# A depthwise convolution with computed taps: whole output tiles, seeded by ScalarE with the left tap and the bias

## The edit

A tile's whole output is one buffer of 2048 columns, three of them. ScalarE seeds all 8 rows with the left tap and the bias (the first column with the bias alone), one tile ahead. VectorE adds the three taps above for the lower four rows, and TensorE's sum, read from PSUM, to the upper four. A tile is stored by one transfer. GpSimd builds the diagonal matrices, in a ring of five. TensorE works tap by tap over both pairs of rows. Pooling writes its copy back in place, kept tiles are pooled at a place in the order of their own, and the small network has its sums over a group made by VectorE, its weights in two partition halves and its taps in three parts.

```diff
-OUT = 5
+OUT = 3
+LATE = 3
-        late = n + LAG if n % TPB < BUSY else max(n + LAG, n // TPB * TPB + TPB)
-        at[late] += [x for x in loads if x[0] != "again"]
+        for x in loads:
+            kind, b, m = x
+            if kind == "pass":
+                at[n + LAG if n % TPB < BUSY else n // TPB * TPB + TPB].append(x)
+            elif kind == "keep":
+                at[(b - 1) * TPB + min(S + m + LATE, TPB - 1)].append(x)
...
-        outs = sb("outs", [P, OUT * HF])
+        outs = sb("outs", [P, OUT * FREE])
-        mats = sb("mats", [P, 2, 3 * P])
+        mats = sb("mats", [P, MATS, P])
...
+            for gg in range(B * GPB):
+                b, g = gg // GPB, gg % GPB
+                gp.wait_ge(taps_set, TAPS_SET * b + (1 if g == 0 else TAPS_SET))
+                for j, k in enumerate(PE_TAPS):
...
+                    gp.affine_select(out=mats[:, m % MATS, :], in_=w.to_broadcast([P, P]),
+                                     compare_op=ALU.is_equal, fill=0.0, base=0, pattern=[[-1, P]],
+                                     channel_multiplier=1).then_inc(mats_built, 1)
...
-                act.activation(unused[:, :], slot(s), ACT.Copy, accum_out=sums[:, i:i + 1])\
+                act.activation(slot(s), slot(s), ACT.Copy, accum_out=sums[:, i // TPG, i % TPG:i % TPG + 1])\
...
+            def store(n):
+                act.wait_ge(done, n + 1)
+                i = n % TPG
+                act.dma_start(out_g[n // TPG][:, i * FREE:(i + 1) * FREE], out_buf(n)).then_inc(stored[n % OUT], 16)
...
+            def start(n):
...
+                act.wait_ge(landed[s], lands)
+                if n >= OUT:
+                    act.wait_ge(stored[n % OUT], 16 * (n // OUT))
+                if t == 0:
+                    act.wait_ge(taps_set, TAPS_SET * b + (1 if g == 0 else TAPS_SET))
+                o = out_buf(n)
+                act.activation(rows(o, 0, ROWS, 0, 1), bias_sb[:, g:g + 1].to_broadcast([P, ROWS]), ACT.Copy)
+                act.activation(rows(o, 0, ROWS, 1, W), rows(xt(n), 0, ROWS, 0, W - 1), ACT.Identity, scale=tap(n, 3),
+                               bias=bias_sb[:, g:g + 1]).then_inc(started, 1)
...
+                if not last_of_batch:
+                    start(n + 1)
+                for what in POOLS[n]:
                     pool(what)
+                if last_of_batch and n < NT - 1:
                     hidden(b + 1)
+                    store(n)
+                    set_taps(b + 1, 0)
+                    start(n + 1)
+                else:
+                    store(n)
...
                 if n >= 2:
-                    pe.wait_ge(moved, n - 1)
+                    pe.wait_ge(done, n - 1)
...
+                    taps_above(0, slots[:, lo:lo + 2 * W], (0,))
+                    taps_above(2, x_n[:, W:3 * W], (0,)).then_inc(first_tap_done, 1)
+                    taps_above(0, slots[:, lo:lo + 2 * W], (1, 2)).then_inc(edge_done, 1)
+                    taps_above(2, x_n[:, W:3 * W], (1, 2)).then_inc(ps_full, 1)
+                if i == TPB - 1 and n < NT - 1:
+                    net(b + 1)
...
                 dve.wait_ge(started, n + 1)
+                add_tap(ob[:, AF:], x_n[:, AF - W:FREE - W], n, 1).then_inc(b_tap1, 1)
+                dve.wait_ge(b_tap1, n + 1)
+                add_tap(rows(ob, RA, ROWS, 1, W), rows(x_n, RA - 1, ROWS - 1, 0, W - 1), n, 0).then_inc(b_tap0, 1)
                 dve.wait_ge(b_tap0, n + 1)
+                add_tap(rows(ob, RA, ROWS, 0, W - 1), rows(x_n, RA - 1, ROWS - 1, 1, W), n, 2)
                 if n % TPB == TPB - 1 and n < NT - 1:
+                    sum_groups(n // TPB + 1)
+                dve.wait_ge(ps_full, n + 1)
+                V.tensor_tensor(ob[:, 0:AF], ob[:, 0:AF], ps[:, :], ALU.add).then_inc(done, 1)
```

More of the change, by code:

```diff
@@ L26 @@
 FREE = ROWS * W
-HALF = ROWS // 2
-HF = HALF * W
+RA = 4
+AF = RA * W
+PE_TAPS = (1, 0, 2)
+MATS = 5
 NT = B * TPB
@@ L38 @@
 PASS = 8
-OUT = 5
+OUT = 3
 BUSY = TPB - LEAD
+BANK = 512
+HI = 64
+KH = GPB * TAPS // 2
+PARTS = ((0, TAPS), (TAPS, KH), (KH, GPB * TAPS))
 assert TPB % S == 0 and (OTHERS - LEAD) % PASS == 0 and PASS == 2 * LEAD
@@ L118, in conv_kernel @@
         slots = sb("slots", [P, S * FREE])
-        outs = sb("outs", [P, OUT * HF])
+        outs = sb("outs", [P, OUT * FREE])
         halo = sb("halo", [P, W])
-        mats = sb("mats", [P, 2, 3 * P])
-        eye = sb("eye", [P, P])
+        mats = sb("mats", [P, MATS, P])
         w1_sb = sb("w1_sb", [P, GPB, HID])
-        w2_sb = sb("w2_sb", [HID + 1, GPB * TAPS, P])
+        w2_sb = sb("w2_sb", [HI + HID + 1, KH, P])
         bias_sb = sb("bias_sb", [P, GPB])
-        sums = sb("sums", [P, TPB])
+        sums = sb("sums", [P, GPB, TPG])
+        group_sums = sb("group_sums", [P, GPB])
         taps = sb("taps", [P, 2, GPB * TAPS])
[L128 to L131, removed]
+        bn = sb("bn", [HI + HID, 8])
+        h_sb = sb("h_sb", [HI + HID + 1, 1])
         GAMMA, BETA, MEAN, VAR, ROOT, RSTD, VAR_EPS, SHIFT = (bn[:, i:i + 1] for i in range(8))
-        conv_ps = [ctx.enter_context(nc.psum_tensor(f"conv_ps{i}", [P, HF], F32)) for i in range(2)]
-        unused = ctx.enter_context(nc.psum_tensor("unused", [P, FREE], F32))
-        hid_ps, taps_ps = unused[:, FREE - 512:FREE - 256], unused[:, FREE - 256:FREE]
+        conv_ps = [ctx.enter_context(nc.psum_tensor(f"conv_ps{i}", [P, AF], F32)) for i in range(2)]
+        hid_ps = ctx.enter_context(nc.psum_tensor("hid_ps", [P, BANK], F32))
+        taps_ps = [ctx.enter_context(nc.psum_tensor(f"taps_ps{i}", [P, BANK], F32)) for i in range(3)]
         landed = [sem(f"landed{i}") for i in range(S)]
@@ L144, in conv_kernel @@
         cleared = sem("cleared")
-        eye_set = sem("eye_set")
+        ones_set = sem("ones_set")
         bn_set = sem("bn_set")
         pooled = sem("pooled")
+        summed = sem("summed")
         hid_full = sem("hid_full")
-        hid_summed = sem("hid_summed")
         h_set = sem("h_set")
@@ L153, in conv_kernel @@
         mats_built = sem("mats_built")
+        started = sem("started")
+        first_tap_done = sem("first_tap_done")
         edge_done = sem("edge_done")
         ps_full = sem("ps_full")
-        moved = sem("moved")
-        started = sem("started")
+        b_tap1 = sem("b_tap1")
         b_tap0 = sem("b_tap0")
-        b_tap2 = sem("b_tap2")
-        a_done = sem("a_done")
-        b_done = sem("b_done")
+        done = sem("done")
         def slot(s):
@@ L173, in rows, with out_buf @@
             return t.rearrange("p (r w) -> p r w", w=W)[:, lo:hi, c0:c1]
[L175 to L181, removed]
+        def out_buf(n):
+            return outs[:, n % OUT * FREE:(n % OUT + 1) * FREE]
         def tap(n, k):
@@ L189, in conv_load, with above @@
             return LANDS["keep", b, i] if i < KEEP else LANDS["again", b, i - KEEP]
+        def above(n):
+            if n % TPG == 0:
+                return halo[:, :]
+            return xt(n - 1)[:, (ROWS - 1) * W:] if n % TPB % S == 0 else None
         block = ctx.enter_context(nc.Block())
@@ L195, in freed @@
             def freed(m):
-                sp.wait_ge(b_done, m + 1)
-                sp.wait_ge(a_done, m + 1)
+                sp.wait_ge(done, m + 1)
                 if m % TPG < TPG - 1:
@@ L237, in load_halo @@
                 else:
-                    sp.wait_ge(cleared, 1)
+                    sp.wait_ge(cleared, 2)
                 sp.dma_start(halo[1:P:2, :], x_rows[g][0, P - 1]).then_inc(halo_in, 16)
@@ L244, in _ @@
                     sp.dma_start(w1_sb[:, :, :], w1).then_inc(const_in, 16)
[L245 to L248, removed]
+                    for j, lo in enumerate((0, HI)):
+                        sp.dma_start(w2_sb[lo:lo + HID, :, :], w2[j]).then_inc(const_in, 16)
+                        sp.dma_start(w2_sb[lo + HID:lo + HID + 1, :, :], b2[j]).then_inc(const_in, 16)
+                    sp.wait_ge(cleared, 2)
+                    for lo in (0, HI):
+                        for i, v in enumerate((gamma, beta, mean, var)):
+                            sp.dma_start(bn[lo:lo + HID, i:i + 1], v.rearrange("(r a) -> r a", a=1))\
+                              .then_inc(const_in, 16)
                     sp.dma_start(bias_sb[:, :], bias).then_inc(const_in, 16)
@@ L256, in _ @@
             for k in range(OUT):
-                sp.wait_ge(stored[k], 16 * len(range(k, 2 * NT, OUT)))
-        CONSTS = 16 * 8
+                sp.wait_ge(stored[k], 16 * len(range(k, NT, OUT)))
+        CONSTS = 16 * 14
+        TAPS_SET = 3
         @block.gpsimd
@@ L262, in _ @@
             gp.memset(halo[:, :], 0.0).then_inc(cleared, 1)
[L263 to L267, removed]
+            gp.memset(bn[:, :], 1.0).then_inc(cleared, 1)
+            gp.memset(h_sb[:, :], 1.0).then_inc(ones_set, 1)
+            for gg in range(B * GPB):
+                b, g = gg // GPB, gg % GPB
+                gp.wait_ge(taps_set, TAPS_SET * b + (1 if g == 0 else TAPS_SET))
```

(160 more changed lines are left out.)

## The program it belongs to

```python
pooled = x.mean(axis=(2, 3))
t = pooled @ w1.T
t = gamma * (t - running_mean) * jax.lax.rsqrt(running_var + EPS) + beta
t = jax.nn.relu(t)
wt = t @ w2.T + b2
wt = wt.reshape(b * DIM, 1, K, K) * jnp.tile(MASK, (b, 1, 1, 1))
out = jax.lax.conv_general_dilated(x.reshape(1, b * c, h, w), wt, window_strides=(1, 1),
    padding=((1, 1), (1, 1)), feature_group_count=b * DIM, ...)
out = out + jnp.tile(bias, (b,))[None, :, None, None]
```

## The kernel as it stood

| what | value |
|---|---|
| median of 3 runs | 1406.64 us (1406.13 to 1408.19) |
| profiled execution, time / span | 1410.62 us / 1408.0 us |
| TensorE, VectorE, ScalarE, GpSimd busy | 1091.9, 955.1, 820.1, 1.0 us |
| TensorE clock granted, mean | 0.956 of full speed |
| DMA moved | 521.83 MB, mean 371 GB/s |
| chain that ended last | DMA 65%, TensorE 13%, ScalarE 9%, VectorE 8% |
| VectorE multiply-add (L443), mean | 1277 ns, 768 times |
| ScalarE pooling of a tile (L277), mean | 1872 ns, 192 times |
| ScalarE seed (L327), PSUM move (L339), mean | 1238 ns, 1108 ns, 192 times each |

### One profiled run, no edit

One profiled execution on the slowest core, in us unless ns is written; L12 is line 12 of the kernel. 1 busy time (PEld: TensorE's weight loads), 2 busy tenths in 40 slices (PEclk: granted clock), 3 DMA queues, 4 the chain that ended last, 5 costly groups with the idle time before them and its releaser, 6 DMA issues.

```text
span 1408.0 us, 8421 instructions
## 1 busy us (share of the span) xinstructions
PE 1091.9 (78%) x2564; PEld 487.7 (35%) x2564; DVE 955.1 (68%) x813; ACT 820.1 (58%) x787; POOL 1.0 (0%) x8
## 2 busy tenths in 40 slices
PE   0004978877987987878798797887798699899998
PEld 0004433333433433333333433333343244444443
DVE  0001676666787576666788666666687768888998
ACT  6886787423587587633378587743357834443443
POOL 0000000000000000000000000000000000000000
PEclk9999998999999999999999899999999889999999
DMA  9998899999999899999999899999999979998555
GB/s 371 421 423 360 345 425 425 424 424 425 379 351 335 330 410 424 425 424 425 403 350 347 306 391 424 425 424 425 424 383 329 325 260 361 370 360 328 209 217 216
DMA packets 100686, 521.83 MB, mean 371 GB/s; under 512 B 11633, under 2 KB 12529, under 8 KB 61730
## 3 DMA queue, kind: packets, MB, share of 16 engines
q1 hardware_dynamic: 45346, 319.95, 58.9%
q10 hardware_dynamic: 55296, 201.35, 35.0%
HBM read 319.93 MB, written 201.33 MB: 370 GB/s over the span
## 4 chain that ended last, share of the span: by engine, by line
DMA 65%; PE 13%; ACT 9%; DVE 8%; issue 4%; SPq 1%; ACTq 0%; DVEq 0%
DMA out_dram<-outs 58%; PE conv_ps L353 12%; DVE outs L443 7%; DMA slots<-x_dram 7%; ACT unused L277 5%; ACT outs L327 3%; ACT outs L339 2%; SPq L232 1%; PE unused L353 1%; DVE mats L438 0%; ACTq L283 0%; DVEq L111 0%; ACT taps L301 0%; ACTq L276 0%; ACTq L338 0%
## 5 line engine op out<-in xcount | busy, mean ns | idle before, releaser
L353 PE MATMUL conv_ps<-slots,mats 128*128 128x510 f32 (+3 forms) x2328 | 1049.8, 607 | 139.3 <-ACT outs L339 138.9
L443 DVE SCALAR_TENSOR_TENSOR outs<-slots,taps,outs 128x1020 f32<-128x1020 f32 x768 | 947.0, 1277 | 304.9 <-ACT outs L327 298.2
L353 PEld LDWEIGHTS conv_ps<-slots,mats 128*128 128x128 f32 x2328 | 452.5, 199 | 725.4 <-issue 718.0
L327 ACT ACTIVATE outs<-slots,bias_sb,taps 128x1024 f32<-128x1024 f32 x192 | 237.7, 1238 | 302.8 <-DMA out_dram<-outs 284.8
L277 ACT ACTIVATE unused<-slots 128x2048 f32<-128x2048 f32 x192 | 359.4, 1872 | 38.4 <-DMA slots<-x_dram 30.4
L339 ACT ACTIVATE outs<-conv_ps,bias_sb 128x1024 f32<-128x1024 f32 x192 | 212.7, 1108 | 234.3 <-DMA out_dram<-outs 125.8
L353 PE MATMUL conv_ps<-eye 128*128 128x128 f32 x44 | 7.1, 340 | 123.5 <-ACT unused L277 123.5
L438 DVE TENSOR_SCALAR mats<-eye,taps 128x128 f32<-128x128 f32 x36 | 8.1, 281 | 127.3 <-ACT taps L301 127.3
L353 PEld LDWEIGHTS conv_ps<-eye 128*128 128x128 f32 x44 | 7.0, 254 | 123.4 <-issue 123.4
L353 PE MATMUL conv_ps<-halo,mats 128*128 128x255 f32 (+1 forms) x72 | 24.1, 483 | 25.2 <-DVE mats L438 25.2
L277 ACT ACTIVATION_READ_ACCUMULATOR unused<-slots 128x1 f32 x192 | 36.0, 187 | 0.0
(11 more groups left out here) (18 smaller groups left out, 3.5 us busy)
## 6 DMA issues: line engine op xcount, KB each, us to landing
slots<-x_dram SPq DMA_DIRECT2D x304, 1024.0 KB, 14.8
out_dram<-outs ACTq DMA_DIRECT2D x384, 512.0 KB, 8.3
halo<-x_dram SPq DMA_DIRECT2D x12, 64.0 KB, 8.4
w_sb<-w_dram SPq DMA_DIRECT2D x1, 288.0 KB
w_sb<-w_dram SPq DMA_DIRECT2D x1, 72.0 KB
w_sb<-b_dram SPq DMA_DIRECT2D x1, 6.0 KB
bn<-gamma_dram SPq DMA_DIRECT2D x1, 0.2 KB
bn<-beta_dram SPq DMA_DIRECT2D x1, 0.2 KB
```

Of the source, the lines that this page charges most:

```text
L327: act.activation(b_half(n), rows(xt(n), HALF - 1, ROWS - 1), ACT.Identity, scale=tap(n, 1), bias=bias_sb[:, g:g + 1]).then_inc(started, 1)
L353: return nc.tensor.matmul(out_ap, lhsT, rhs, start=start, stop=stop)
L443: return V.scalar_tensor_tensor(o, xr, tap(n, k), o, ALU.mult, ALU.add)
```

## Timing with the edit

Change in run time: -3.0%.

The changed kernel takes 1364.43 us (median of 4 runs, 1360.08 to 1370.35) beside 1406.83 us for the kernel before: ratio 0.970, 95% interval 0.9662 to 0.9738, 42 us less. The profiled execution took 1365.15 us, its span is 1363.3 us.

A forecast was written before the change was run, and what follows sets the result against it. The prediction took DMA to bound the first three batches and TensorE the last. It summed 128 us of start, three batches of 319 us and a last batch of 250 us to 1335 us, range 1298 to 1390.

The forecast's parts named there:

- this mechanism: First three batches: if engines alternate packets of both queues, stores get about a third; whole-tile stores double packet and share.
- pooling the kept tiles at one a tile: ScalarE's order of work: kept tiles pooled one a tile instead of in a crowd; no separate size given.
- The start: Time before the three batches' terms in the sum: keeps its 128 us.
- A batch: Each of the first three batches: about 340 us before the change, about 319 us after it.
- two thirds of the gap: First three batches: two thirds of the gap between about 340 us and 306 us at 425 GB/s should go.
- 5 us lost at each turn: Between batches: matrices and seed now wait for the taps one after another, costing some 5 us.
- The last batch: End of the kernel, where TensorE sets the pace: its work is unchanged, so about 250 us stays.
- TensorE's work and VectorE's time for a tile: TensorE's work left alone; VectorE exchanges one of four operations for a plain add of about the same length.
- The rival, slower by store latency: Stores under load take 14.8 us, three buffers give 7.4 us a tile, about 1445 us; any slower end 0.09.

## Looking back

### Why the prediction was right, and where its sizes and one of its steps were not

**Main cause of the 42 us.** DMA moves a tile in packets, one row of a partition each. Whole-tile stores have 8 KB packets where half-tile stores had 4 KB, against loads of 8 KB. In the kernel before, the DMA engines passed 7784 load packets and 7831 store packets in the same 200 us, in turns of one row each, so stores got a third of the bytes. Splitting the changed kernel's stores in two put it back to 1397.3 us (+33). Splitting the loads of the kernel before instead, which makes the packets equal from the other side, took that kernel to 1372.8 us (-33). The prediction named this mechanism (engines that alternate packets of both queues, so that a doubled packet raises the stores' share), and it held. The Trainium skill, "DMA: Bandwidth & Descriptors", section "Queues, rings and completion order", says that each DMA engine goes round the queues with work packet by packet. The nearly equal counts agree with the taking of turns. The same section of the Trainium skill has a packet hold about 9 to 17 descriptors; in this trace the turn passes after a single row, and the measurement decides here.

**Why a share matters when the rate doesn't change.** With loads waiting in depth, DMA moved 420 to 425 GB/s before and after. The share decides how long that depth lasts. A batch has a stock of loads that may go early. With a third of the rate for stores the stock is gone by about tile 33; from then on a load goes out only when a tile's slot comes free, one load for one store, and the kernel before moved 349 GB/s there (370 to 460 us: 15 loads for 30 half stores). With equal packets tiles are stored faster and the stock lasts longer: with the old pooling places (next paragraph) the first 32 tiles of a batch took 190 to 191 us instead of 231 to 232, the rest 111 to 114 instead of 92 to 95, and DMA stayed full. In the changed kernel itself the pause takes the early gain back (228 to 229 us for the first 32 tiles), so there the gain shows late: from tile 32 to the last 84.5 to 87.6 us, and in the last batch 257 instead of 269 us.

**The step that failed: pooling the kept tiles at one a tile.** The prediction counted it as a gain against a crowd of pooling at the batch's end. It was a cost: with the kept tiles pooled at their old places and all else as changed, the kernel took 1328.6 us, 36 us less. The new place comes before the load has landed: ScalarE waited 39.8 us for the first kept tile, and in order behind that wait stood the store and the next seed. The kernel before has no such wait: its ScalarE stood idle for 38.4 us in all ahead of 192 poolings, the changed kernel's for 150.2. The new place is one reason and the stores' new share the other: with the new places but 4 KB store packets the wait was 10 us, and in the kernel before with only its loads split it was 26. The prediction did not ask what its own larger share would do to the landing of the tiles to be pooled.

DMA ran at 424 GB/s through the pause, so no bytes were lost there, and one could take the pause to be free. But what moved in the pause (305 to 344 us) was 15.9 MB of loads and 0.65 MB of stores; that used up the stock at one go, and the rest of the batch (370 to 455 us) ran at 365 GB/s. With the old places that part (330 to 440 us) ran at 424. A pause with full queues is paid for later, when loads go out again only as slots come free. This account by a stock of loads fits the rates of all the kernels here; no run changed the stock alone.

**Sizes.** The start was put at 128 us, and the first seed comes at 134.5 (135.0 before). A batch was put at about 340 us before and 319 after, and measured 335 and 324. The prediction's own words (two thirds of the gap of 34 us gone, 5 us lost at each turn) give about 322, not 319, so part of the miss is in its sum. Two thirds of the gap to the 306 us of 130 MB at 425 GB/s were to close, and 38% did (10.9 of 28.8), with the pause as the reason: with the old pooling places, which cut it to 16 to 20 us, a batch took 311 to 314. The last batch was to keep 250 us; it took 269 before and 257 after, because its first 32 tiles also gained from the share (183 to 168 us; 186 with the changed kernel's stores split). These three, 6.5 + 15 + 7, are the 28 us between the 1335 us of the sum and the profiled 1363 us span; all were too low, so none hid another. No row shows the 128 us or the 250 us. The 5 us expected at each turn, where the next batch's taps are waited for, did not come: last seed to first seed takes 9.8 us, 9.7 to 10.0 before. TensorE's work and VectorE's time for a tile stayed as forecast (the plain add takes 1215 ns, a multiply-add 1281).

**The rival, slower by store latency.** In the prediction's way to end slower a whole store was to take a load's 14.8 us and the three buffers 7.4 us a tile. A whole store landed in 9.0 us: stores gained the share that loads lost, whose landing went to 23.8 us.

**Order, buffers and the work at the batches' turns together** are worth less than either: with 4 KB stores and the old pooling places, what remains of the change took 1387.8 us, ratio 0.987 (0.980 to 0.995), about 19 us less than the kernel before. They were not separated further.

### What to carry to other kernels

Where two DMA queues compete, look at the packets and not only at the rate: here, with work in both queues, the one with rows of half the size got half the bytes of the other, and a change of tile shape shifts that share without meaning to. Treat loads that may run early as a stock and spread it over the whole phase, since in these runs both too large a share for loads and a pause of the engines spent it early, and the phase then ended on single transfers. Before putting a wait on an in-order engine at an earlier place, find its load's place in the queue, and find it again after every change of the queues' share: the store and the seed behind the wait stop too.

### What the runs showed of the hardware that was not expected

With few transfers waiting, load packets took longer, and the DMA share stayed near 1 though the rate fell. In the changed kernel, 370 to 455 us (15 loads of 9.7 us, so one or two at a time), the loads' 15.55 MB took 53.5% of 16 engines' 85 us, 46.8 engine-us for a MB; in the kernel before, 150 to 350 us (54 loads of 20.2 us, five or six at a time), 66.6% of 200 us for 55.64 MB, 38.3. The stores took 38 and 39 in the same two stretches. So a share of 0.97 is no proof of full DMA. Why load packets are slower then was not tried.

The pause also lowered TensorE's granted clock, here by stretch through the pause and after it:

```profile
310.00:320.00 10.00, 5.64 (x14) 2.20 (x12) 0.12 (x1) 0.00 (x0) 0.00 (x0) 0.90 1.01 425
320.00:330.00 10.00, 0.00 (x0) 0.00 (x0) 0.00 (x0) 0.00 (x0) 0.00 (x0) 0.50 1.01 422
...
350.00:360.00 10.00, 5.90 (x8) 2.55 (x9) 7.75 (x8) 6.13 (x8) 0.89 (x1) 0.55 1.01 428
360.00:370.00 10.00, 10.00 (x31) 5.62 (x30) 9.86 (x9) 7.03 (x9) 0.00 (x0) 1.00 0.96 362
```

TensorE stopped for 38 us, the clock went to 0.5 of full speed (1.2 GHz of 2.4), and the first tile after the pause was computed there: its 12 matmuls span 7.8 us, where 12 took 5.4 us in the kernel before. The mean clock of the run is lower than before (0.935 against 0.956) although the kernel is faster.
